# A Mamba block and eight gated experts on one chip: the first convolution moved off the weights, epsilon on GpSimd, and new orders of work

## The chip, the cores and the metric
One Trainium2 chip, all 8 of its cores. Each core runs the same program on its own 2 of the 16 sequences. The metric is the device time of the slowest core in microseconds (us), lower is better. Before the change the median of 3 runs is 165.05 us (164.8 to 166.18).

## What is computed
Per sequence `x` of 256 tokens with 128 features, in float32:

```python
x = x + mamba(layernorm(x) * g1 + b1)
h = layernorm(x) * g2 + b2
x = x_in + x + relu(h @ w1 + b1f) @ w2 + b2f ; x = layernorm(x)          # the block's end
x = layernorm(x + sum over 8 experts e of (silu(x @ Wg[e]) * (x @ Wu[e])) @ Wd[e])

# mamba: 256 inner channels, 16 states, 4 taps
xi, z = split(x @ in_proj.T)                  # 256 columns each
xc = silu(causal_conv4(xi) + conv_b)          # per channel
dt, B, C = split(xc @ x_proj.T);  dt = softplus(dt @ dt_proj.T + dt_b)
h_t = exp(dt_t * A) * h_(t-1) + dt_t * B_t * xc_t      # for each of the 16 states
y = (sum over states of h_t * C_t + D * xc) * silu(z);  out = y @ out_proj.T
```

## The kernel before
A core's two sequences are called chunk 0 and chunk 1. Channels lie on the 128 partitions, the two halves of the 256 inner channels (`t` = 0, 1) beside each other, so that a state's tile is 128x512. Every engine has one program, written by hand, and semaphores tie them.

**Front, chunk 0.** `norm1` (VectorE statistics, epsilon added by VectorE in `ln_stats`, power -0.5 on GpSimd in `rsqrt`, scaling on VectorE), a transpose by TensorE, `evac1` to `xnT`. In and out of that, TensorE spreads the convolution's weights over the partitions (`spread_rows`: a row of ones against the row `conv_row`, 2 matmuls of 512 columns), VectorE multiplies them into the input projection (`scale_taps`: 4 products of 128x256 make `wconv`), and `conv` then does projection and convolution in one: 4 matmuls per half, each against `xnT` shifted by one more token. `silu_x` makes `xc`, `x_proj` the rows of dt, B and C, `split_bc` brings them to `bc`, `dt_proj` and `softplus` make `dt`. `wake` is a run of matmuls on zeros that writes nothing of use.

**Scan stage.** For state n: ScalarE makes the decay (`direct`: 2 exponentials of 128x255 into one of four PSUM banks), GpSimd the input (`dbx`, "w n": `slots` from `u` and `b_rep`), VectorE scans (`scan`) and multiplies by C (`read`), TensorE adds the result to `ps_y` (`sum_y`) and spreads the rows of C (`spread_c`, "c q", for two states each). `b_rep` is filled by DMA (`load_b`, "b q") from the rows that `store_bc` wrote to memory. In among it ScalarE and TensorE do chunk 1's convolution, z, x_proj and dt_proj. States 16 to 31 are chunk 1's; their exponentials are set aside (`aside`) and brought later (`bring`), and 12 of their results are added on GpSimd (`add`, tile `chain`).

**Chunk 0's tail.** `gate`, `out_proj`, `norm2`, a transpose, the two-layer feed-forward (`ffn1`, `relu`, `ffn2`), `norm3`, a transpose, `x_hi` and `x_lo` (the two parts into which a float32 is split for fast matmuls).

**Experts.** 32 steps g (16 per chunk) on TensorE: `gates`, `ups`, and two steps later `down`. Between them stands chunk 1's own tail at places that the tables give. GpSimd and ScalarE split the experts' weights (`split_hi`, `split_lo`, `split_down`). At the end `norm4` and the store.

The order of everything that stands "beside" is set by the tables `PE_AT`, `DVE_AT`, `ACT_AT`, `POOL_AT`, `SP_AT`: a number is a place, below zero ahead of the first expert step (for TensorE and VectorE -40 + n is beside state n of chunk 0), from zero on the step g. `placed` sorts the names by it. An engine never goes past an instruction that waits.

The change touches `build`'s tables and the functions `spread_rows`, `conv`, `z`, `x_proj` (TensorE), `scale_taps`, `ln_stats`, `clean_ring`, `split_hi(0)` (VectorE), `silu_x` (ScalarE) and `rsqrt` (GpSimd).

## Time and profile before

| | |
|---|---|
| median of 3 runs | 165.05 us (164.8 to 166.18) |
| the profiled execution | 166.81 us, the span of its slowest core (core 5) 165.0 us; the other seven 161.8 to 163.3 us |
| TensorE busy | 141.1 us (85%) |
| VectorE, ScalarE, GpSimd busy | 111.9, 96.7, 92.1 us |
| DMA | 11.94 MB, mean 72 GB/s |

Engines in rows: PE is TensorE (PEld its weight loads), DVE VectorE, ACT ScalarE, POOL GpSimd, SP the queue that issues most DMAs. A row of the timeline gives start and length in us, engine, line, operation and tiles, "x n" for how many merged, and in brackets how long the engine had been idle and what ended that. Four matmuls in float32 are 8 records. One VectorE scan takes 1.2 us, a read 0.67 us. Stages on core 5: front to 22 us, scan stage to 53 us, chunk 0's tail to 70 us, experts to 160 us.

### The profile page before, as it was taken

What the parts mean: (1) busy time and instruction counts of PE and PEld (TensorE: products, weight loads), DVE (VectorE), ACT (ScalarE), POOL (GpSimd) and SP (SyncE); (2) the same over time, 40 slices, a digit from 0 to 9 for tenths busy, and PEclk for the clock granted to TensorE, in tenths of its full rate; (3) what the DMA queues carried; (4) which work ended last, traced back from release to release, by engine and by line L of the source; (5) the groups of instructions that cost most, each with busy time, mean ns of one, the idle gap of its engine ahead of it and who ended that gap; (6) DMA issues with size and microseconds to landing.
All of it is one profiled execution on the core that took longest, in us unless ns stands there. A gap on an engine that the chain in (4) does not pass through costs nothing.

```text
span 165.0 us, 2605 instructions; the slowest of 8 cores (161.8 to 165.0 us)
## 1 busy us (share of the span) xinstructions
PE 141.1 (85%) x851; PEld 114.6 (69%) x851; DVE 111.9 (68%) x203; ACT 96.7 (59%) x183; POOL 92.1 (56%) x82
## 2 busy tenths in 40 slices
PE   5999669886666959899997989999969999999980
PEld 3378465433323849698895976787849999999970
DVE  2452489999897980889999854281365568776632
ACT  4222799999999945676546750214345745555510
POOL 3110059999968987789999999860043601000001
PEclk9999999999999996999999999999987999999998
DMA  5870069902798068517000000000000000010001
GB/s 130 200 250 2 8 61 258 279 14 66 146 303 258 0 136 245 131 64 233 21 6 0 0 0 0 6 0 0 0 0 0 4 0 0 4 32 0 2 0 36
DMA packets 11508, 11.94 MB, mean 72 GB/s; under 512 B 1214, under 2 KB 7398, under 8 KB 11495
## 3 DMA queue, kind: packets, MB, share of 16 engines
q1 hardware_dynamic: 11205, 11.68, 26.8%
q8 instruction: 7, 0.11, 0.3%
q10 hardware_dynamic: 290, 0.09, 0.2%
q14 instruction: 6, 0.05, 0.1%
...
## 4 chain that ended last, share of the span: by engine, by line
issue 33%; PE 26%; POOL 18%; DVE 12%; ACT 7%; DMA 2%; POOLq 1%; DVEq 0%; ACTq 0%
POOL slots L1074 8%; POOL chain L1083 6%; DVE slots L895 5%; POOL w_lo L1099 3%; ACT ps_d L660 3%; DVE slots L904 3%; PE ps_d L349 2%; PE ps_d L367 2%; PE ps_d L475 2%; PE ps_d L479 2%; DMA sg<-conv_row 2%; PE ps_d L476 1%; PE ps_d L465 1%; PE ps_y L343 1%; POOL rstd L1058 1%
## 5 line engine op out<-in xcount | busy, mean ns | idle before, releaser
L1074 POOL TENSOR_TENSOR slots<-u,b_rep 128x512 f32<-128x512 f32 x31 | 38.9, 1276 | 12.5 <-DVE b_rep L888 11.9
L895 DVE TENSOR_TENSOR_SCAN slots<-ps_d,slots 128x512 f32<-128x512 f32 (+1 forms) x33 | 38.2, 1179 | 1.5 <-ACT ps_d L660 1.0
L1058 POOL TENSOR_TENSOR rstd<-ve,minus_half 128x2 f32<-128x2 f32 x8 | 5.6, 698 | 46.1 <-DVE ve L829 46.0
L475 PE MATMUL ps_d<-x_hi,w_lo 128*128 128x256 f32 x84 | 25.7, 306 | 1.5 <-ACT x_hi L698 0.7
L714 ACT ACTIVATE sg<-ps_d 128x512 f32<-128x512 f32 x21 | 12.5, 593 | 19.4 <-PE ps_d L479 19.4
L479 PE MATMUL ps_d<-x_lo,w_hi 128*128 128x256 f32 x84 | 23.6, 281 | 0.0
L476 PE MATMUL ps_d<-x_hi,w_hi 128*128 128x256 f32 x84 | 23.5, 279 | 0.0
L955 DVE TENSOR_TENSOR hm<-sg,ps_d 128x512 f32<-128x512 f32 x21 | 14.3, 681 | 8.8 <-PE ps_d L479 7.9
L1099 POOL TENSOR_TENSOR w_lo<-w_stage,w_hi 128x1024 fp32r<-128x1024 f32 x8 | 19.0, 2372 | 2.3 <-ACT w_hi L702 2.3
L425 PE MATMUL ps_y<-slots,ident 128*128 128x512 f32 x30 | 15.3, 607 | 5.7 <-DVE slots L904 5.7
L475 PEld LDWEIGHTS ps_d<-x_hi,w_lo 128*128 128x128 f32 x84 | 16.0, 190 | 3.5 <-issue 2.1
L904 DVE TENSOR_TENSOR slots<-slots,ps_c 128x512 f32<-128x512 f32 x25 | 16.2, 673 | 3.1 <-PE ps_c L399 3.1
L476 PEld LDWEIGHTS ps_d<-x_hi,w_hi 128*128 128x128 f32 x84 | 16.0, 191 | 0.6 <-issue 0.5
L479 PEld LDWEIGHTS ps_d<-x_lo,w_hi 128*128 128x128 f32 x84 | 15.9, 190 | 0.1
L1083 POOL TENSOR_TENSOR chain<-chain,slots 128x512 f32<-128x512 f32 x12 | 15.4, 1284 | 0.9 <-DVE slots L904 0.5
L660 ACT ACTIVATE ps_d<-dt,a_neg 128x255 f32<-128x255 f32 x36 | 14.9, 459 | 0.0
L1105 POOL TENSOR_TENSOR wd_lo<-w_down,wd_hi 128x512 fp32r<-128x512 f32 x8 | 10.5, 1333 | 7.1 <-ACT wd_hi L708 7.1
L518 PE MATMUL ps_f<-hm,w_down 128*128 128x256 f32 x56 | 14.4, 378 | 0.0
L475 PE MATMUL ps_c<-x_hi,w_lo 128*128 128x256 f32 x44 | 13.5, 307 | 0.1
L714 ACT ACTIVATE sg<-ps_c 128x512 f32<-128x512 f32 x11 | 6.5, 594 | 10.6 <-PE ps_c L479 10.6
L479 PE MATMUL ps_c<-x_lo,w_hi 128*128 128x256 f32 x44 | 12.6, 286 | 0.0
L476 PE MATMUL ps_c<-x_hi,w_hi 128*128 128x256 f32 x44 | 12.5, 283 | 0.0
...
## 6 DMA issues: line engine op xcount, KB each, us to landing
...
```

The source lines that it names most:

```text
L425: mm(ps_y[:, :], ident[:, :], slot(n), start=False, stop=False).then_inc(y_summed, 1)
L475: mm(dst[:, tile(i)], w_lo[:, e, part, f], x_hi[:, c, :], start=True, stop=False)
L476: mm(dst[:, tile(i)], w_hi[:, e, part, f], x_hi[:, c, :], start=False, stop=False)
L479: last = mm(dst[:, tile(i)], w_hi[:, e, part, f], x_lo[:, c, :], start=False, stop=True)
L518: last = mm(acc, w_down[:, e, f], hm[:, p % 2, t], start=False, stop=stop)
L660: last = fn(dst[:, t, 1:L], dt[:, c, t * L + 1:(t + 1) * L], ACT.Exp, scale=a_neg[:, t, n:n + 1])
L714: fn(sg[:, p % 2, :], gate_bank(g)[:, :], ACT.Silu).then_inc(silu_ready, 1)
L895: nc.vector.tensor_tensor_scan(slot(g)[:, at], decay(g)[:, at], slot(g)[:, at], 0.0, ALU.mult, ALU.add).then_inc(scanned, 1)
L904: tt(both(slot(g)), both(slot(g)), twice(bank[:, tile(n % 2)]), ALU.mult).then_inc(read_out, 1)
L1074: tt(both(slot(g)), both(u[:, c, :]), twice(b_rep[:, q % B_RING, tile(g % 2)]), ALU.mult).then_inc(w_ready, 1)
L1083: tt(chain[:, :], chain[:, :], slot(NS + n), ALU.add).then_inc(chained, 1)
L1099: tt(w_lo[:, e, :, :], w_stage[:, e % STAGE_RING, :, :], w_hi[:, e, :, :].bitcast(F32), ALU.subtract).then_inc(w_lo_made, 1)
```

## The change
- Chunk 0's and chunk 1's convolution no longer use weights multiplied by taps. `in_proj` projects first (1 matmul per half). For chunk 0's half 0, VectorE convolves (`convolve`: one product and three multiply-adds from PSUM into `acc`). For chunk 0's half 1 and for chunk 1, ScalarE copies the projection to `xin` (`copy_in`) and TensorE convolves by 4 matmuls per half with diagonal matrices of the taps (`tap_diag`), which ScalarE makes (`make_taps`, 4 copies of 128x128 for each half). `spread_rows`, `scale_taps`, the row `conv_row` and its DMA are gone.
- The first run of fillers is 20 matmuls where it was 8, and 6 behind the spread rows.
- Epsilon is added on GpSimd in `rsqrt`, ahead of the power, for all 8 norms.
- `split_hi(0)` moves from VectorE's front to ScalarE behind state 2; chunk 1's `copy_in` stands on ScalarE behind state 3, its `conv` on TensorE behind state 0.
- All tables but the rest of ScalarE's are new.

```diff
-            def scale_taps():
-                dve.wait_ge(win_loaded, DMA)
-                for k in range(TAPS):
-                    dve.wait_ge(rows_spread, k // 2 + 1)
-                    tt(wconv[:, k, :], win_sb[:, 0:DI], ps_d[k // 2][:, k % 2 * DI:k % 2 * DI + DI], ALU.mult).then_inc(wconv_made, 1)
+            def convolve(src):
+
+                dve.wait_ge(in_done, 2)
+                for k in reversed(range(TAPS)):
+                    late = TAPS - 1 - k
+                    if late == 0:
+                        ts(acc, src[:, 0:L], col("taps", k), None, ALU.mult).then_inc(acc_steps, 1)
+                    else:
+                        dve.wait_ge(acc_steps, late)
+                        nc.vector.scalar_tensor_tensor(acc[:, late:], src[:, 0:L - late], col("taps", k), acc[:, late:],
+                                                       ALU.mult, ALU.add).then_inc(acc_steps, 1)
...
+            def in_proj(c, t, dst):
+                pe.wait_ge(win_loaded, DMA)
                 pe.wait_ge(xnT_ready, c + 1)
-                if c == 1 and t == 0:
+                if c == 1:
 
                     pe.wait_ge(w_first, 1)
                     pe.wait_ge(b_copied[0], 1)
+                mm(dst, win_sb[:, blk(t)], xnT[:, c, TAPS - 1:], start=True, stop=True).then_inc(in_done, 1)
+
+            def conv(c, t, dst):
+                pe.wait_ge(xin_ready, c + 1)
+                pe.wait_ge(taps_made, NT * TAPS if t == 0 else TAPS)
                 for k in range(TAPS):
-                    since(pe, wconv_made, k + 1 if c == 0 and t == 0 else 0)
-                    last = mm(dst, wconv[:, k, blk(t)], xnT[:, c, k:k + L], start=(k == 0), stop=(k == TAPS - 1))
+                    last = mm(dst, tap_diag[:, t, k, :], xin[:, t, k:k + L], start=(k == 0), stop=(k == TAPS - 1))
...
             pe.wait_ge(zeroed, 1)
-            wake(8, ps_y)
-            spread_rows()
-            wake(6, ps_y)
+            wake(20, ps_y)
             turn1(0, ps_d[2])
             wake(4, ps_y)
-            conv(0, 0, ps_d[3][:, 0:L])
+            in_proj(0, 1, ps_d[1][:, 0:L])
+            in_proj(0, 0, ps_d[0][:, 0:L])
+            z(0, 0)
+            conv(0, 1, ps_d[1][:, 0:L])
+            z(0, 1)
             turn1(1, ps_d[2])
-            conv(0, 1, ps_c[0][:, 0:L])
-            z(0)
...
+            def make_taps(t):
+                for k in range(TAPS):
+                    fn(tap_diag[:, t, k, :], ident[:, :], ACT.Copy, scale=col("taps", t * TAPS + k)).then_inc(taps_made, 1)
...
+            make_taps(1)
             evac1(0, ps_d[2])
-            act.wait_ge(ident_made, 1)
+            copy_in(0, ps_d[1])
+            make_taps(0)
...
             def rsqrt(k, c):
                 pool.wait_ge(ln_var[k], c + 1)
+                nc.gpsimd.tensor_scalar(ve[:, k, c, :], mv[:, k, c, :, 1], EPS, None, ALU.add).then_inc(ln_eps[k], 1)
+                pool.wait_ge(ln_eps[k], c + 1)
...
-ACT_AT = {"split_hi 1": -34.5, "scale_x": -29.5, "aside 2": -26.5, "aside 3": -25.5, "aside 4": -24.5,
+ACT_AT = {"split_hi 0": -37.5, "copy_in 1": -36.5, "split_hi 1": -34.5, "scale_x": -29.5, "aside 2": -26.5,
...
```

**ScalarE at the start of chunk 0's scan stage.** `ps_d<-dt,a_neg` x2 is one state's decay, `w_hi` the split of an expert's weights, `hm<-ps_f` the copy of chunk 1's projection. Before, then after:

```order
L751 ACTIVATE b_rep<-ps_d 128x512
L754 ACTIVATE ps_d<-xnT 128x2
L660 ACTIVATE ps_d<-dt,a_neg 128x255 x8
L702 ACTIVATE w_hi<-w_stage 128x1024
L660 ACTIVATE ps_d<-dt,a_neg 128x255 x4
```

```order
L771 ACTIVATE b_rep<-ps_d 128x512
L774 ACTIVATE ps_d<-xnT 128x2
L678 ACTIVATE ps_d<-dt,a_neg 128x255 x2
L720 ACTIVATE w_hi<-w_stage 128x1024
L678 ACTIVATE ps_d<-dt,a_neg 128x255 x2
L656 ACTIVATE hm<-ps_f 128x2x256
L678 ACTIVATE ps_d<-dt,a_neg 128x255 x4
L720 ACTIVATE w_hi<-w_stage 128x1024
L678 ACTIVATE ps_d<-dt,a_neg 128x255 x4
```

Two instructions stand there that did not: a split of an expert's weights and the copy. Nothing of ScalarE's later work has moved.

**TensorE in the same stage.** `ps_y<-slots,ident` is one state's sum, `pick_r` rows a spread of C (`ps_c`). Before:

```order
L367 MATMUL ps_f<-xnT,wconv 128x256 x8
L422 MATMUL ps_y<-xc,diag_d 128x256 x2
L425 MATMUL ps_y<-slots,ident 128x512
L399 MATMUL ps_c<-bc,pick_r 128x256 x2
L425 MATMUL ps_y<-slots,ident 128x512
L399 MATMUL ps_c<-bc,pick_r 128x256 x2
```

After:

```order
L362 MATMUL ps_f<-xnT,win_sb 128x256 x2
L420 MATMUL ps_y<-xc,diag_d 128x256 x2
L423 MATMUL ps_y<-slots,ident 128x512
L397 MATMUL ps_c<-bc,pick_r 128x256 x2
L368 MATMUL ps_f<-hm,tap_diag 128x256 x8
L423 MATMUL ps_y<-slots,ident 128x512
L397 MATMUL ps_c<-bc,pick_r 128x256 x2
```

Chunk 1's convolution stood ahead of state 0's sum; now it stands behind it and behind a spread of C, and waits for ScalarE's copy.

**GpSimd up to chunk 0's second norm** (`rstd`). `slots` rows are states' inputs, `w_lo` rows splits of experts' weights. Before:

```order
L1074 TENSOR_TENSOR slots<-u,b_rep 128x512 x5
L1099 TENSOR_TENSOR w_lo<-w_stage,w_hi 128x1024
L1074 TENSOR_TENSOR slots<-u,b_rep 128x512 x5
L1099 TENSOR_TENSOR w_lo<-w_stage,w_hi 128x1024
L1074 TENSOR_TENSOR slots<-u,b_rep 128x512 x2
L1099 TENSOR_TENSOR w_lo<-w_stage,w_hi 128x1024
L1074 TENSOR_TENSOR slots<-u,b_rep 128x512 x3
L1099 TENSOR_TENSOR w_lo<-w_stage,w_hi 128x1024
L1074 TENSOR_TENSOR slots<-u,b_rep 128x512
L1089 TENSOR_TENSOR xb<-xf,b_rows 128x256 x2
L1074 TENSOR_TENSOR slots<-u,b_rep 128x512 x2
L1058 TENSOR_TENSOR rstd<-ve,minus_half 128x2
```

After:

```order
L1104 TENSOR_TENSOR slots<-u,b_rep 128x512 x10
L1129 TENSOR_TENSOR w_lo<-w_stage,w_hi 128x1024
L1104 TENSOR_TENSOR slots<-u,b_rep 128x512 x2
L1129 TENSOR_TENSOR w_lo<-w_stage,w_hi 128x1024
L1104 TENSOR_TENSOR slots<-u,b_rep 128x512 x3
L1129 TENSOR_TENSOR w_lo<-w_stage,w_hi 128x1024
L1104 TENSOR_TENSOR slots<-u,b_rep 128x512
L1119 TENSOR_TENSOR xb<-xf,b_rows 128x256 x2
L1104 TENSOR_TENSOR slots<-u,b_rep 128x512 x4
L1086 TENSOR_SCALAR ve<-mv 128x2
L1088 TENSOR_TENSOR rstd<-ve,minus_half 128x2
```

Ahead of the norm stand 20 inputs and 3 splits where 18 inputs and 4 splits stood, and the addition of epsilon.

## Rows read from the trace of the kernel before

**Rows 1.** Cores view: span and mean granted TensorE clock
```profile
core 1: 163.3 us, clock 0.990
core 2: 161.8 us, clock 0.975
```
**Rows 2.** Timeline of core 1: x_proj read out; x_hi of chunk 0, of chunk 1
```profile
17.38 0.42 DVE L872 CAST bc<-ps_c 104x256 fp32r<-104x256 f32 x1 [2.24 <-PE ps_c L383]
...
69.16 0.38 ACT L698 ACTIVATE x_hi<-ps_d 128x256 fp32r<-128x256 f32 x1 [1.33 <-PE ps_d L337]
...
121.28 0.38 ACT L698 ACTIVATE x_hi<-ps_d 128x256 fp32r<-128x256 f32 x1 [0.73 <-PE ps_d L337]
```
**Rows 3.** Timeline of core 2: the same three places
```profile
15.66 0.42 DVE L872 CAST bc<-ps_c 104x256 fp32r<-104x256 f32 x1 [2.24 <-PE ps_c L383]
...
66.05 0.38 ACT L698 ACTIVATE x_hi<-ps_d 128x256 fp32r<-128x256 f32 x1 [1.24 <-PE ps_d L337]
...
118.18 0.38 ACT L698 ACTIVATE x_hi<-ps_d 128x256 fp32r<-128x256 f32 x1 [0.73 <-PE ps_d L337]
```
**Rows 4.** Core 1 in windows; PE, PEld, DVE, ACT, POOL busy, clock, DMA, GB/s
```profile
60.00:64.00 4.00, 3.82 (x14) 3.39 (x15) 1.35 (x2) 2.04 (x5) 3.92 (x4) 0.63 1.00 240
```
**Rows 5.** Timeline of core 5, the front
```profile
1.06 1.89 PE L343 MATMUL ps_y<-idle 128*128 128x256 bf16 x8 [1.06 <-DVE idle L973]
...
3.92 3.75 PE L349 MATMUL ps_d<-sg,ones 1*128 1x512 f32 x4 [0.98 <-DMA sg<-conv_row]
...
5.06 0.60 DVE L834 TENSOR_SCALAR xn<-xf,mv,rstd 128x128 f32<-128x128 f32 x2 [0.83 <-POOL rstd L1058]
...
5.10 0.23 ACT L737 ACTIVATE a_neg<-a_exp_sb 128x32 f32<-128x32 f32 x1
...
10.15 3.63 PE L367 MATMUL ps_d<-xnT,wconv 128*128 128x256 f32 x8
...
13.83 1.89 PE L367 MATMUL ps_c<-xnT,wconv 128*128 128x256 f32 x8
```
**Rows 6.** Core 5 to 22 us, groups: busy us, mean ns | idle before
```profile
L854 DVE TENSOR_TENSOR wconv<-win_sb,ps_d 128x256 f32<-128x256 f32 x4 | 1.5, 418 | 1.3 <-PE ps_d L349 1.3
...
L741 ACT ACTIVATE diag_d<-ident,par 128x128 f32<-128x128 f32 x2 | 0.7, 388 | 0.0
...
L640 ACT ACTIVATE xnT<-ps_d,par 128x256 f32<-128x256 f32 x1 | 0.6, 566 | 4.2 <-PE ps_d L337 4.2
L848 DVE TENSOR_SCALAR xnT<-ps_d,par 128x256 f32<-128x256 f32 x1 | 0.5, 545 | 2.6 <-PE ps_d L337 2.6
...
L645 ACT ACTIVATE xc<-ps_d,par 128x256 f32<-128x256 f32 x1 | 0.5, 473 | 3.1 <-PE ps_d L367 3.1
```
**Rows 7.** Timeline of core 5, scan stage
```profile
22.97 0.57 ACT L751 ACTIVATE b_rep<-ps_d 128x512 f32<-128x512 f32 x1
...
26.93 1.04 ACT L702 ACTIVATE w_hi<-w_stage 128x1024 fp32r<-128x1024 f32 x1
...
42.54 1.22 DVE L895 TENSOR_TENSOR_SCAN slots<-ps_d,slots 128x512 f32<-128x512 f32 x1 [0.57 <-ACT ps_d L660]
```
**Rows 8.** Timeline of core 5, chunk 0's second norm
```profile
54.85 2.52 POOL L1074 TENSOR_TENSOR slots<-u,b_rep 128x512 f32<-128x512 f32 x2
...
56.10 1.29 DVE L829 TENSOR_SCALAR ve<-mv 128x2 f32<-128x2 f32 x1
...
57.47 0.70 POOL L1058 TENSOR_TENSOR rstd<-ve,minus_half 128x2 f32<-128x2 f32 x1
```
**Rows 9.** The page's costliest groups: busy us, mean ns | idle before
```profile
L1074 POOL TENSOR_TENSOR slots<-u,b_rep 128x512 f32<-128x512 f32 x31 | 38.9, 1276 | 12.5 <-DVE b_rep L888 11.9
...
L1099 POOL TENSOR_TENSOR w_lo<-w_stage,w_hi 128x1024 fp32r<-128x1024 f32 x8 | 19.0, 2372 | 2.3 <-ACT w_hi L702 2.3
...
L1083 POOL TENSOR_TENSOR chain<-chain,slots 128x512 f32<-128x512 f32 x12 | 15.4, 1284 | 0.9 <-DVE slots L904 0.5
```
**Rows 10.** Waits of TensorE from 69 us on: us in total, times, longest
```profile
PE ps_y L434 <- POOL chain L1083: 0.6, 1, 0.6
```

More of the change, by code:

```diff
@@ L25 @@
 PACKED = _at
-PE_AT = {"c 2": -39.4, "c 3": -39, "z 1": -36.4, "c 4": -34.7, "x_proj 1": -34.6, "dt_proj 1": -34, "c 5": -31.7,
[4 rows of a table removed]
-         "turn_y": 19.8}
-DVE_AT = {"split_bc 1": -36.7, "dt_x 1": -33.3, "scan 0": -8.6, "scan 1": -7.03, "read 0": -7, "read 1": -6.4,
[6 rows of a table removed]
-ACT_AT = {"split_hi 1": -34.5, "scale_x": -29.5, "aside 2": -26.5, "aside 3": -25.5, "aside 4": -24.5,
[6 rows of a table removed]
+PE_AT = {"c 2": -39.3, "conv 1": -39.2, "c 3": -38.4, "z 1": -38, "x_proj 1": -37.2, "c 4": -37, "dt_proj 1": -34.1,
[4 rows of a table added]
+         "turn_y": 19}
+DVE_AT = {"split_bc 1": -36.1, "dt_x 1": -33.7, "scan 0": -7.7, "scan 1": -7.05, "read 0": -7, "read 1": -6.999,
[6 rows of a table added]
+ACT_AT = {"split_hi 0": -37.5, "copy_in 1": -36.5, "split_hi 1": -34.5, "scale_x": -29.5, "aside 2": -26.5,
[6 rows of a table added]
           "split_down 1": 10, "split_down 2": 11, "split_down 3": 12, "turned_h": 13, "relu 0": 13.6, "relu 1": 13.7,
@@ L73, in placed, with build @@
         yield name, [int(n) for n in numbers]
-def build(nc, x, packed, conv_row, win, xproj, dtproj, wout, w1, w2, ffn_b2, wg, wu, wd, bc_dram, out):
+def build(nc, x, packed, win, xproj, dtproj, wout, w1, w2, ffn_b2, wg, wu, wd, bc_dram, out):
     NCH, L, DM = x.shape
@@ L163, in build @@
         sg = sb("sg", [P, 2, 2 * L])
-        conv_sb = sg[0:1, :, :].rearrange("p a b -> p (a b)")
         hm = sb("hm", [P, 2, 2 * L])
+        xin = hm.rearrange("p a b -> p (a b)")[:, 0:NT * (TAPS - 1 + L)].rearrange("p (t l) -> p t l", t=NT)
+        acc = y2[:, 0:L]
         res = xn
@@ L197, in build @@
         ln_var = [sem(f"ln_var{k}") for k in range(4)]
+        ln_eps = [sem(f"ln_eps{k}") for k in range(4)]
         ln_rstd = [sem(f"ln_rstd{k}") for k in range(4)]
@@ L343, in wake @@
                     mm(dst[:, 0:256], idle[:, 0:P], idle[:, :], start=True, stop=True)
-            def spread_rows():
-                pe.wait_ge(zeroed, 3)
-                pe.wait_ge(conv_loaded, DMA)
-                for k in range(2):
-                    mm(ps_d[k][:, :], ones[0:1, :], conv_sb[:, k * 512:(k + 1) * 512],
-                       start=True, stop=True).then_inc(rows_spread, 1)
             def turn1(c, dst):
@@ L380, in x_proj @@
                 since(pe, sz_ready, NCH * c)
-                for t in range(NT):
-                    pe.wait_ge(xc_ready, NT * c + t + 1)
-                    last = mm(dst[0:XP, 0:L], xproj_sb[:, t, :], xc[:, c, tile(t)], start=(t == 0), stop=(t == NT - 1))
+                for n, t in enumerate((1, 0) if c == 0 else (0, 1)):
+                    pe.wait_ge(xc_ready, NT * c + n + 1)
+                    last = mm(dst[0:XP, 0:L], xproj_sb[:, t, :], xc[:, c, tile(t)], start=(n == 0), stop=(n == NT - 1))
                 last.then_inc(xproj_done, 1)
@@ L590, in beside @@
                         turn4(ps_y)
-            conv(1, 0, ps_f[:, 0:L])
-            conv(1, 1, ps_f[:, L:2 * L])
+            for t in range(NT):
+                in_proj(1, t, ps_f[:, tile(t)])
             for n in range(NS):
@@ L823, in ln_stats @@
                 last.then_inc(ln_steps[k], 1)
-                dve.wait_ge(ln_steps[k], 2 * c + 1)
+                dve.wait_ge(ln_steps[k], c + 1)
                 for j in range(NJ):
                     last = nc.vector.bn_aggr(mv[:, k, c, j, :], stats[:, k, c, j, :])
-                last.then_inc(ln_steps[k], 1)
-                dve.wait_ge(ln_steps[k], 2 * c + 2)
-                ts(ve[:, k, c, :], mv[:, k, c, :, 1], EPS, None, ALU.add).then_inc(ln_var[k], 1)
+                last.then_inc(ln_var[k], 1)
             def ln_norm(k, c, dst, src):
@@ L1011, in beside @@
                         norm4_end(0, ps_y)
+                    if name == "split_hi":
+                        split_hi(*numbers)
                     if name == "split_bc":
```

73 lines of the change are left out of this document (43 added, 30 removed), and 60 rows, old and new, of tables (ACT_AT, DVE_AT, PE_AT, POOL_AT).

## The prediction
> **What bounds the kernel now.** I read the cores view first, then the same three places on two cores' timelines, because the cores differ by themselves and so show how a delay travels. In [rows 1] core 1 takes 163.3 us and core 2 161.8 us. On core 1 the first output of x_proj is read out at 17.38 us [rows 2], on core 2 at 15.66 us [rows 3]. From there both run like clockwork: 51.8 and 50.4 us to x_hi of chunk 0, 52.1 us on both from there to x_hi of chunk 1, then 42.0 and 43.6 us to the end. The 1.4 us in the first piece and the 1.6 us in the last are TensorE's clock: core 1 shows 0.63 as granted clock from 60 to 64 us [rows 4], the lower of its two levels (1.2 against 2.4 GHz) for most of that stretch, and core 2 falls once as well, but at the start of chunk 1's experts. Each of them pays once; core 5, the slowest here, pays at both places, and so has 165.0 us. The reader is to see that a core's time is the front plus constants: what the front loses is never caught up. The profiled execution took 166.81 us for a span of 165.0, that is 1.8 us around it. A core that pays once and has the slowest front gives 17.4 + 51.8 + 52.1 + 42.0 = 163.3, with 1.8 around it 165.1, which is the median of the runs shown (165.05). I make the sum against this case, not against the profiled core 5, whose second payment is 1.6 us above it.
>
> Why is the front long? In [rows 5] the first normed tile is there at 5.66 us, but TensorE is busy with the spread rows (3.75 us, from 3.92 on) and then fillers, and the convolution's 8 records start only at 10.15 and take 3.63 us where the same 8 take 1.89 us from 13.83 on. The clock row says 1.00 there all along, yet the same shape lasts twice as long: TensorE stood at 1.2 GHz until about 13.7 us on this core, and it got up only after the wide fillers behind the one-row matmuls.
>
> **The front, part by part.** Removed: spread rows 3.75 us, four products of 0.42 us (L854 in [rows 6]), 8 matmuls of the first convolution. New path, on core 5's clock:
> - Norm done at 5.7. I cost the epsilon on GpSimd at what VectorE's took: the trace has no GpSimd operation of this form. Bounds: nothing, and 0.7 us, the power on the same two columns [rows 8]; I take a value near the low end, because the same two columns cost VectorE 0.17 us and GpSimd's power is the heavier operation: 0.1 us in the sum over the norms on the path. At the upper bound it would be 0.5 us a norm.
> - ScalarE is free at 5.33 [rows 5]. It makes four diagonals first, 0.39 us each in [rows 6] with their starts 0.34 apart: 6.7. Evacuation 0.57: 7.3.
> - TensorE: 20 fillers at 1.89 / 8 us each from 1.06 end at 5.8 and hold nothing up. Projection of half 1: two records, 0.43 us at full clock: 7.8. The copy to xin 0.47 (as L645): 8.3. Meanwhile the other projection and half of z; then the convolution, 4 matmuls, 1.8: about 10.4. Two SiLU of 0.47: 11.3. x_proj 0.9: 12.3.
> - VectorE: second projection at 8.2, then one product 0.55 (L848) and three of 0.42 to 0.55 from PSUM with a wait on itself each, 10.2; then norm of chunk 1 0.6, the dt weights 0.7, its evacuation 0.55, cleaning 0.2: 12.3. The two arms end together, so neither has slack.
> With the clock low in the first two projections that is 12.7. For the slowest of eight cores I take **12.8** against 17.4: **-4.6**. Bounds: 12.2 and, with the clock low in the convolution too, 14.6.
>
> **What is given back in the scan stage: +1.4.** ScalarE gets a split of an expert's weights (1.04 us) and the copy of chunk 1's projection (0.57 us, as the 128x512 copy) ahead of state 4 [rows 7]. VectorE did that split in the front while it waited. ScalarE is full there: scan 11 already waits 0.57 us for its decay [rows 7]. So scan 11 comes 1.04 + 0.57 = 1.6 us later than the front would allow, less some 0.2 us of idle time in ScalarE: 1.4. Scans 2 to 10 are not touched, since their decays were made well ahead. Bounds: 0 (were the decays far ahead) and 1.6.
>
> **TensorE's convolution of chunk 1: 0.** On the old clock ScalarE is free at 23.5 and needs 3.3 us for four states up to 26.93 [rows 7], 0.82 a state. So the copy ends at 23.6 + 1.6 + 1.04 + 0.57, about 27.0, and the convolution of 2 x 1.89 us at 30.8. ScalarE asks for it behind four more states, another split and a table load of 1.3 us: 32.5. Queued behind it are the sums of states 1 and on, which free slots for GpSimd's inputs 9 and on, and the spread of C for states 6 and 7, wanted some 2 us later still. The cover is 1.7 us; beyond it every us of delay goes to xc, x_proj and scan 8.
>
> **The second norm: 0.** Before, VectorE's epsilon took 1.29 us instead of 0.17, to the end of a GpSimd product (54.85 + 2.52) [rows 8]; then the power at 57.47. Moving it to GpSimd frees VectorE, but the power still stands behind GpSimd's queue: two products more and one split less, 2 x 1.28 - 2.37 = +0.2 us [rows 9]. VectorE meanwhile does two scans, which end when rstd comes. So the 1.1 us that look free are not on the path. The Trainium skill, "SBUF — State Buffer", section "SBUF: two separate sides", has an exclusive lock of the ports that VectorE and GpSimd share, which the loser waits out for a whole instruction; by it alone the change would win 1.1 us, by the queue nothing. The trace agrees on the lock with its 1.29 us.
>
> **To the experts: +0.3.** One more spread of C (c 11) stands ahead of the first expert step and waits for the read of state 19, which VectorE does behind the third norm. Bounds 0 and 0.9 (0.67 for the read, 0.2 and more for the matmuls).
>
> **Experts with chunk 1's scans: 0.** From the third norm to the last add GpSimd has the same work: 7 inputs, 11 adds, 3 splits, 30.2 us, against 10, 10 and 2, 30.3 us [rows 9]. TensorE waits 0.6 us for it [rows 10], so they are level and both shift alike. VectorE enters the experts one read ahead, and has two scans, two reads and the gates in step 10, where it has to wait for TensorE's last sums in any case; that wait is their cover.
>
> **Chunk 1's norms: -0.3.** The residual now comes ahead of the power, under the statistics, and all four of ffn2's pieces stand together.
>
> Sum: -4.6 + 1.4 + 0.3 - 0.3 + 0.1 = -3.1 from 165.05: **161.9 us**, 1.9% faster.
>
> **Rivals.**
> 1. ScalarE's extra work hides: no +1.4 but 0 to 0.3, that is 160.5 to 160.8. For it: decays are made up to four states ahead. Against it: the wait of 0.57 us in [rows 7]. Chance 0.17.
> 2. Half is given back on GpSimd. The rows b 7 for states 14 and 15 are now issued behind store_bc 1 and the 512 KB of expert 3, and three more down weights go ahead of b 4. Every us that GpSimd then waits shows at the second norm, since 20 inputs stand ahead of it. Some 2 to 3 us: 163.5 to 164.9. Against it: the products stay three states ahead of the scans. Chance 0.17.
> 3. No gain, or slower: the clock. TensorE now idles between its first sums and chunk 1's convolution. If it falls to 1.2 GHz there, the convolution takes 3.7 us more and eats its cover of 1.7 (+2.0), and z, x_proj and dt_proj, 0.9 + 0.9 + 0.45 us at full clock, are on the path and double (+2.2): 161.9 + 4.2 = 166.1. It decides from +3.2 on, the forecast's whole gain. For it: TensorE falls in the trace wherever it waited in the tail [rows 4]. Against it: three steps would all have to fall into one such stretch, which on core 1 covers some 3 us by its 0.63 (4 us x 0.37 / 0.5). Chance 0.10. The Trainium skill, "TensorE: Matmul & The Clock Gate", section "HAM oscillation — how this bites in real kernels", says that gaps of waiting throttle the clock for the next piece of work; that speaks against this order, and I give it that chance and no more.
> 4. The new front doesn't do what it says: TensorE stays at 1.2 GHz through it, 14.6 instead of 12.8, 163.7. For it: in the old front it stayed low to 13.7 us. Against it: then most of that was the one-row matmuls. Chance 0.08.
>
> **How the numbers follow.** The forecast as summed has 0.48 (its own range 160.9 to 163.2). Rival 1 is faster by over 1% (below 163.4), rivals 2 and 4 mostly within 1%, rival 3 half and half. A difference under 1% is about what a measurement of this kernel can't tell from none. Faster 0.48 + 0.17 + a quarter of rivals 2 and 4 (0.06) and a little of the rest = 0.73; slower 0.07; within 1% 0.20. The range takes in rivals 1, 2 and 4: **159.8 to 164.8**.
>
> **What will show it.** The first read of x_proj by VectorE at 12.2 to 13 us on all cores, with little spread between them; the convolution's 8 records at 1.9 us; scan 11 waiting about 2 us for ScalarE; from x_proj to x_hi 53.1 us on a core that pays the clock once and 51.7 on one that does not; 52.1 and 42.0 us after that. GpSimd waiting for b_rep would speak for rival 2, records of 0.45 us and more at chunk 1's convolution for rival 3. The forecast is wrong if the pieces behind the front do not stay near 52 and 42 us.

## The result, and the profile after

The changed kernel takes 163.89 us (median of 20 runs, 162.5 to 165.82). The ratio to the kernel before is **0.9887, 95% interval [0.9859, 0.9916]**: 1.1% faster, where 1.9% was forecast. (The kernel before had a median of 166.13 in the same 20 pairs, since some of its runs were disturbed; the ratio leaves those out.) The time lies inside the range of 159.8 to 164.8, at the place that the prediction gave to a rival.

The cores view of the changed kernel, best and worst core of the profiled run (its time 163.85 us):
```profile
core 2: 157.9 us, clock 0.965
...
core 7: 162.1 us, clock 0.953
```
Before, the best and the slowest core were 3.2 us apart (161.8 and 165.0 us); here it is 4.2. Averaged over the runs that the ratios use, the mean core went from 162.1 to 162.3 us (by the chip) to 160.0, the slowest of eight from 163.3 to 163.9 us to 161.7. So a part of the gain is lost in the spread, and the metric is the slowest core.

I cut each core's span at five places, the prediction's and hT, and averaged over eight cores: two profiles of the kernel before (the second is run c2), three of the changed one (the others are runs c1 and c3). hT is the second norm's output, transposed for the feed-forward; x_hi is the block's output as the experts read it.

| piece, us | before | changed | difference | forecast |
|---|---|---|---|---|
| to the first read of x_proj | 16.74 | 12.78 | -4.0 | -4.6 |
| to hT of chunk 0 (scan stage, second norm) | 42.34 | 44.98 | +2.6 | +1.4 |
| to x_hi of chunk 0 | 8.97 | 9.18 | +0.2 | 0 |
| to hT of chunk 1 (experts, chunk 1's scans) | 42.57 | 41.39 | -1.2 | +0.3 |
| to x_hi of chunk 1 | 9.55 | 8.86 | -0.7 | -0.3 |
| to the end | 42.53 | 42.53 | 0 | 0 |

The forecast's +0.1 for the epsilon is not in a row of its own; its +0.3 is for c 11, which stands behind x_hi. The front gained less than forecast, the scan stage lost more, and the experts and chunk 1's norms gained what the forecast did not have.

**The front, core 0 of the changed kernel** (timeline: start, length, engine, line, operation, idle time before and its releaser):
```profile
1.04 3.79 PE L346 MATMUL ps_y<-idle 128*128 128x256 bf16 x20 [1.04 <-DVE dA L1003]
...
7.33 1.10 PE L362 MATMUL ps_d<-xnT,win_sb 128*128 128x256 f32 x4 [0.31 <-ACT xnT L641]
...
8.71 1.89 PE L368 MATMUL ps_d<-hm,tap_diag 128*128 128x256 f32 x8
...
12.42 0.42 DVE L899 CAST bc<-ps_c 104x256 fp32r<-104x256 f32 x1
```
This is the forecast path: the 8 records of the convolution take 1.89 us, where the first half in [rows 5] took 3.63, and the first read comes at 12.42 instead of 15.66 to 17.38 in [rows 2, 3]. The same rows on core 7:
```profile
1.04 4.45 PE L346 MATMUL ps_y<-idle 128*128 128x256 bf16 x20 [1.04 <-DVE dA L1003]
...
7.75 2.05 PE L362 MATMUL ps_d<-xnT,win_sb 128*128 128x256 f32 x4
...
10.44 1.89 PE L368 MATMUL ps_d<-hm,tap_diag 128*128 128x256 f32 x8
...
14.10 0.42 DVE L899 CAST bc<-ps_c 104x256 fp32r<-104x256 f32 x1 [0.24 <-PE ps_c L381]
```
The projection's 4 records take 2.05 instead of 1.10 us: TensorE is at the lower of its two levels, 1.2 GHz, there. (The clock row says 1.00 on this core, as the prediction reports it for the old front of [rows 5]; on core 3, where the same records take 2.04 us, it says 0.50.) In three profiles of the changed kernel five cores of 24 have the first read at 13.6 to 15.0 us, the other 19 at 12.1 to 12.7.

**The scan stage, core 4 of the changed kernel**, VectorE and GpSimd:
```profile
39.13 1.22 DVE L922 TENSOR_TENSOR_SCAN slots<-ps_d,slots 128x512 f32<-128x512 f32 x1 [1.75 <-ACT ps_d L678]
...
41.74 2.50 POOL L1104 TENSOR_TENSOR slots<-u,b_rep 128x512 f32<-128x512 f32 x2 [1.98 <-DMA b_rep<-bc_dram]
44.19 2.36 POOL L1129 TENSOR_TENSOR w_lo<-w_stage,w_hi 128x1024 fp32r<-128x1024 f32 x1
...
44.87 2.23 DVE L907 TENSOR_TENSOR u<-dt,xc 128x512 f32<-128x512 f32 x1
```
Scan 11 waits 1.75 us for ScalarE, against 0.57 in [rows 7]: 1.2 us more, where 1.4 was forecast. But there is a second thing. GpSimd waited for the rows b 7 before inputs 14 and 15, so its split of expert 2's weights (w_lo) starts at 44.19 and ends at 46.55. VectorE starts chunk 1's u at 44.87, and this product, 0.69 us in chunk 0, takes 2.23: it ends 0.55 us after the split. Its row shows no wait, only length. In the three profiles u takes over 1.0 us on 20 cores of 24, and 1.8 us on average over all 24. The Trainium skill, "SBUF — State Buffer", section "Who interferes with whom", has a VectorE instruction with two inputs in SBUF contend with a GpSimd instruction that reads SBUF, and whichever issues first blocks the other for the whole instruction; dt and xc both lie there, and the trace agrees.

On 22 of the 24 cores the second norm's scaling (`xn`) then stands behind VectorE's own scans, so what u loses is lost to hT. The other two, one of them core 1 here, show a second path:
```profile
44.48 0.68 DVE L907 TENSOR_TENSOR u<-dt,xc 128x512 f32<-128x512 f32 x1
...
44.55 2.83 POOL L1129 TENSOR_TENSOR w_lo<-w_stage,w_hi 128x1024 fp32r<-128x1024 f32 x1
...
55.91 0.73 DVE L854 TENSOR_SCALAR xn<-ps_d,mv,rstd 128x128 f32<-128x128 f32 x2 [1.53 <-POOL rstd L1088]
```
Here u came first and is short, and the split is the longer one (2.83 instead of 2.36 us). Yet the piece takes 45.10 us: GpSimd waited 2.84 us for b 7, its queue is late, and the norm waits 1.53 us for its power.

A long u can cost more than its length. TensorE's next sum waits about as long as u takes (2.14 us on core 7, 0.68 on core 2), and on 7 of the 15 cores with u at 1.9 us or more the last sums of chunk 0 then run at 1.2 GHz. Core 7 in windows:
```profile
52.00:54.00 2.00, 2.00 (x7) 1.60 (x6) 0.17 (x2) 2.00 (x6) 2.00 (x3) 0.50 0.91 314
```
On these cores hT comes 11.5 to 12.0 us behind u's end, on the 15 others of the 22 at 10.4. In the profiles of e1, e2, e10, e15 and e16 below, where u is short on most cores, the last sums keep the full clock on all 40; the wait was not tested by itself.

**The experts.** Waits of TensorE from x_hi of chunk 0 to hT of chunk 1 (us in total, times, longest), kernel before, core 0 of its second profile:
```profile
PE ps_y L399 <- DVE slots L904: 0.8, 1, 0.8
PE ps_y L434 <- POOL chain L1083: 0.6, 1, 0.6
PE ps_d L475 <- DVE hm L955: 0.4, 1, 0.4
PE ps_d L475 <- ACT sg L714: 0.4, 1, 0.4
PE ps_d L337 <- DVE xn L834: 0.2, 1, 0.2
```
Changed kernel, core 1, its second profile:
```profile
PE ps_d L473 <- DVE hm L982: 1.0, 1, 1.0
PE ps_d L473 <- ACT sg L732: 0.6, 1, 0.6
```
The wait for the chain, the only one that the prediction priced [rows 10], is gone, and so is one of 0.8 us ahead of a spread of C. 2.4 us of waits became 1.6. The spread c 11, which stood between expert matmuls, now stands ahead of the first of them, partly under ScalarE's x_hi: from x_hi to that matmul it is 0.72 us on the cores of the changed kernel, 0.53 before.

**The page's groups after the change**, GpSimd's products (39.0 us against 38.9 in [rows 9]) and its epsilon:
```profile
L1104 POOL TENSOR_TENSOR slots<-u,b_rep 128x512 f32<-128x512 f32 x31 | 39.0, 1278 | 14.4 <-DVE b_rep L915 10.1
...
L1086 POOL TENSOR_SCALAR ve<-mv 128x2 f32<-128x2 f32 x8 | 1.7, 217 | 42.1 <-DVE mv L848 42.1
```

### The profile page after: what moved, and what is told of

Read it like the earlier page. It is cut to its first block, busy times and chain, and to the rows that moved or that the text cites. A ratio compares the mean times of both kernels' runs of the same rounds, so it can differ in the third digit from the quotient of the medians.

```text
span 162.1 us, 2624 instructions; the slowest of 8 cores (157.9 to 162.1 us)
## 1 busy us (share of the span) xinstructions
PE 139.5 (86%) x853; PEld 116.1 (72%) x853; DVE 111.1 (69%) x194; ACT 100.8 (62%) x194; POOL 93.8 (58%) x90
## 4 chain that ended last, share of the span: by engine, by line
PE 50%; POOL 21%; DVE 10%; issue 8%; DMA 6%; ACT 1%; SPq 1%; POOLq 1%; DVEq 0%
POOL slots L1104 6%; POOL w_lo L1129 5%; DMA b_rep<-bc_dram 4%; POOL chain L1113 4%; PE ps_y L423 4%; PE ps_d L473 4%; PE ps_d L477 3%; PE ps_d L474 3%; POOL wd_lo L1135 3%; PE ps_f L514 2%; PE ps_f L513 2%; PE ps_f L512 2%; POOL rstd L1088 2%; PE ps_f L368 2%; DMA xf<-x 2%
## 5 line engine op out<-in xcount | busy, mean ns | idle before, releaser
L473 PE MATMUL ps_d<-x_hi,w_lo 128*128 128x256 f32 x84 | 25.2, 300 | 2.3 <-DVE hm L982 1.1
L1086 POOL TENSOR_SCALAR ve<-mv 128x2 f32<-128x2 f32 x8 | 1.7, 217 | 42.1 <-DVE mv L848 42.1
L423 PE MATMUL ps_y<-slots,ident 128*128 128x512 f32 x30 | 16.3, 642 | 4.6 <-DVE slots L931 4.6
L697 ACT ACTIVATE ps_d<-dA 128x512 f32<-128x512 f32 x14 | 8.3, 600 | 8.3 <-DVE slots L922 8.2
L982 DVE TENSOR_TENSOR hm<-sg,ps_c 128x512 f32<-128x512 f32 x11 | 7.5, 684 | 8.5 <-PE ps_c L477 6.9
```

The source lines that it names most:

```text
L423: mm(ps_y[:, :], ident[:, :], slot(n), start=False, stop=False).then_inc(y_summed, 1)
L473: mm(dst[:, tile(i)], w_lo[:, e, part, f], x_hi[:, c, :], start=True, stop=False)
L982: tt(hm[:, p % 2, :], sg[:, p % 2, :], up_bank(g)[:, :], ALU.mult).then_inc(hm_ready, 1)
```

## Experiments

Ratios are against the kernel before, run beside each kernel; "mean core" and "slowest core" are averages of the spans over the runs that the ratio uses. To be read beside them: changed kernel 159.8 to 160.0 and 161.6 to 161.7 us, kernel before 162.1 to 162.3 and 163.3 to 163.9.

### Is it GpSimd's split that holds u up?

Theory: b 7 comes late, the split slides to where VectorE wants u, and u pays for it. Edit e1, repeated as e15:
```diff
-"w 13": -41, "w 14": -25.2, "w 15": -15.5, "split_lo 2": -15.3, "w 16": -15,
+"w 13": -41, "split_lo 2": -25.3, "w 14": -25.2, "w 15": -15.5, "w 16": -15,
```


> The changed kernel with one entry of GpSimd's table moved: split_lo 2 goes from behind input 15 to ahead of input 14, into the wait for the rows b 7 (about 2 us of waiting on core 4). Theory: in the changed kernel this split runs (2.36 us from 44.2 us on) while VectorE forms u of chunk 1, and holds that product up from 0.68 to some 2.2 us on five cores. Then here u takes 0.68 to 0.7 us again on all cores, the piece from the first read of x_proj to hT of chunk 0 shrinks from 44.6 to about 43.4 us, and the kernel is 1.2 to 1.4 us faster than the changed one (about 162.6 us). Rival A: GpSimd's order does not matter there, the piece is set by ScalarE's wait at scan 11 alone: u short or not, the piece stays at 44.6. Rival B: the product behind the wait hits u instead, u takes about 1.3 us and 0.7 us of the gain are left.

Measured: u at 0.68 to 0.90 us on seven cores, 1.25 on one, and 43.2 to 44.2 us from the first read to hT, as expected. But the ratio was 0.9904 [0.986, 0.9947], no better than the changed kernel. Four cores of its profile have a late front (13.8 to 14.6 us), and what else took the gain is in the windows of core 4 (busy time of PE, PEld, DVE, ACT, POOL; granted clock; DMA share; GB/s):
```profile
84.00:88.00 4.00, 4.00 (x30) 3.78 (x30) 3.94 (x6) 2.48 (x4) 3.92 (x4) 0.93 0.01 4
88.00:92.00 4.00, 4.00 (x26) 3.72 (x25) 2.50 (x4) 2.70 (x4) 4.00 (x3) 0.81 0.01 2
92.00:96.00 4.00, 4.00 (x27) 3.80 (x26) 1.50 (x3) 1.28 (x3) 3.92 (x4) 0.81 0.00 0
96.00:100.00 4.00, 4.00 (x17) 2.63 (x16) 3.34 (x4) 0.95 (x2) 4.00 (x4) 0.81 0.00 0
```
TensorE is busy all the time and has 0.81 as granted clock. All eight cores show this stretch in the profiles of e1, e3, e4 and e6, which ran on one chip, and no core in those of the other kernels, on other chips. The piece from x_hi of chunk 0 to hT of chunk 1 took 42.6 to 42.7 us on cores 0 to 3 and 43.5 to 43.6 on cores 4 to 7, instead of 41.4. The Trainium skill, "TensorE: Matmul & The Clock Gate", section "Seeing it yourself", has a limit on current that takes a die to 13/16 of its clock under dense matmuls on three or more cores. The 0.81 agrees; on the other chips all eight cores have 1.00 at the same work, so there the measurement decides against it. So I repeated e1 beside the changed kernel (c3):

> The changed kernel with split_lo 2 ahead of input 14, once more, beside the changed kernel. The first run of it fell on a chip that lowered TensorE's clock in the experts, and the kernel was no faster than the changed one. Theory: that hid the gain; with the clock at 1.00 there the scan stage is 43.2 to 44.2 us, the experts' piece 41.4, and it is 1.2 to 1.5 us faster than the changed kernel beside it, by the mean over the cores and by the slowest. Rival: the gain was given back by something else, and the two are equal again.

Core 0 of e15, GpSimd and VectorE:
```profile
38.45 2.34 POOL L1129 TENSOR_TENSOR w_lo<-w_stage,w_hi 128x1024 fp32r<-128x1024 f32 x1
...
41.96 2.50 POOL L1104 TENSOR_TENSOR slots<-u,b_rep 128x512 f32<-128x512 f32 x2 [1.17 <-DMA b_rep<-bc_dram]
...
44.86 0.69 DVE L907 TENSOR_TENSOR u<-dt,xc 128x512 f32<-128x512 f32 x1
```
The split fills the wait, GpSimd is idle when u comes, and u takes 0.68 or 0.69 us on all eight cores. The mean core is 158.1 us against 159.8 of c3 beside it, the slowest 160.3 against 161.6; ratio 0.981 [0.975, 0.987], against 0.9893 [0.9823, 0.9963] for c3. The experts' piece is 41.4 in both. So moving the split is worth 1.7 us on the mean core (standard error 0.4) and 1.3 on the slowest (0.6). One core's piece to hT, at 44.8 us, is above the 44.2 that was expected.

e2 cures the cause and leaves GpSimd's order alone:
```diff
-"b 6": 7.6, "store_bc 1": 7.99, "expert 3": 8, "b 7": 8.1,
+"b 6": 7.6, "b 7": 7.98, "store_bc 1": 7.99, "expert 3": 8,
```


> The changed kernel with one entry of SyncE's table moved: the rows b 7 (B for states 14 and 15 of chunk 0) are asked for ahead of store_bc 1 and expert 3. Theory: GpSimd's wait of 1.3 to 3 us for these rows goes; inputs 14 and 15 and the split behind them then end before VectorE forms u of chunk 1, so u takes 0.69 us and the piece from the first read to hT of chunk 0 is 43.2 to 44.2 us where the changed kernel has 44 to 46: 1.2 us faster. Rival: the rows still come late, because other transfers are on the way, and GpSimd's split stays where VectorE wants u: no change, 163.5 us.

Core 5 of e2:
```profile
37.95 3.73 POOL L1104 TENSOR_TENSOR slots<-u,b_rep 128x512 f32<-128x512 f32 x3
41.63 2.37 POOL L1129 TENSOR_TENSOR w_lo<-w_stage,w_hi 128x1024 fp32r<-128x1024 f32 x1
...
44.56 0.68 DVE L907 TENSOR_TENSOR u<-dt,xc 128x512 f32<-128x512 f32 x1
```
No wait for the rows, the split ends at 44.00, u is free. Ratio 0.9741 [0.9646, 0.9835], mean core 158.0, slowest 159.6 us. u takes 0.68 us on seven cores and 0.97 on one. The piece to hT is 43.2 to 44.2 us on five cores, as expected; the other three have 44.8 to 44.9. On these chunk 1's convolution took 5.4 us instead of 3.7, and TensorE's granted clock was 0.50 from 44 to 48 us as well. Two different edits give a gain of like size, and both have in common the short u and, on all cores but one of e2, a GpSimd that is done with the split before u. They do not separate the two paths of core 4 and core 1 above: each edit ends both. In core 0 of e15 GpSimd still waits for b 7 and nothing is lost by it: the wait costs only by where it puts the split.

### What holds the front?

e8 and e9 change the number of fillers ahead of the first transposition:
```diff
-            wake(20, ps_y)
+            wake(8, ps_y)      # e9: wake(26, ps_y)
```


> The changed kernel with 8 instead of 20 matmuls of filler ahead of the first transposition. Theory: these fillers are what lets TensorE do the first projections and the convolution at 2.4 GHz; without 12 of them every core does them at 1.2 GHz, the 4 records of the projection take 2.0 us instead of 1.1 and the convolution up to 3.6 instead of 1.9, and the first read of x_proj comes at 14 to 15 us on all cores, where one to three of eight have it now: 1.5 to 2 us slower by the mean over the cores, 1 us or less by the slowest. Rival: the clock comes up by itself when the real work begins, the fillers buy nothing, first read 12.5 us.

Core 4 of e8:
```profile
1.04 1.89 PE L346 MATMUL ps_y<-idle 128*128 128x256 bf16 x8 [1.04 <-DVE dA L1003]
...
7.90 2.05 PE L362 MATMUL ps_d<-xnT,win_sb 128*128 128x256 f32 x4
...
10.59 2.96 PE L368 MATMUL ps_d<-hm,tap_diag 128*128 128x256 f32 x8
...
15.33 0.42 DVE L899 CAST bc<-ps_c 104x256 fp32r<-104x256 f32 x1 [0.25 <-PE ps_c L381]
```
First read at 13.5 to 15.6 us on all cores, 14.7 on average (12.6 in the changed kernel beside it), mean core 161.7, ratio 1.0009 [0.9984, 1.0033]. On the slowest core the loss is 1.7 us, where 1 or less was expected. Without these 12 small matmuls the whole change gains nothing on the slowest core, and 0.5 us on the mean one. This is rival 4 of the prediction, made to happen: 14.6 us was its number.

> The changed kernel with 26 instead of 20 matmuls of filler there, 0.11 us each at full clock, so that they end at 5.6 us, about when the first normed tile is ready, instead of at 4.8. Theory: the cores with a late front (14 to 15 us) are those on which TensorE stood idle for over a microsecond ahead of the first transposition or had not got to 2.4 GHz; six more close the gap, all cores have the first read at 12.4 to 12.9 us, and the slowest of eight is 1 to 1.5 us faster. Rival: the late fronts come from the arrival of x alone, some stay at 14 to 15 us and the time does not move, or the fillers delay the transposition by up to 0.5 us.

With 26 fillers the first read is at 12.0 to 12.8 us on all eight cores, as expected, but the slowest core is 161.3 us against 161.7 of the changed kernel beside it, within the scatter: ratio 0.9872 [0.9834, 0.991]. The size was wrong: the mean core has what it had (159.8 us), since only late fronts had something to gain. u was held up on all eight cores (1.6 to 2.7 us); how much of the front's gain that hid isn't shown by this run.

### Orders or code?

e3 (repeated as e14) is the changed code with the old orders of TensorE, VectorE, GpSimd and SyncE; e4 (repeated as e13) is the code before with the new orders of these four:
```diff
# e3: changed code
-PE_AT, DVE_AT, POOL_AT, SP_AT   (of the change)
+PE_AT, DVE_AT, POOL_AT, SP_AT   (of before, with "conv 1": -39.2, without add_x)
```


> The changed kernel's code (new front, epsilon on GpSimd, copy and convolution of chunk 1, split of expert 0 on ScalarE) with the old orders of TensorE, VectorE, GpSimd and SyncE. Theory: the front gains its 4 us or more (first read of x_proj near 12.5 us), and the 1.9 us that the changed kernel gains from x_hi of chunk 0 to x_hi of chunk 1 come from the orders, so that this piece is 52.1 us again here. In the scan stage the old orders were laid for a ScalarE with less to do: from the first read to hT 42.2 plus 1.4 at least. Together about 162 to 163.5 us. Rival A: the 1.9 us come from the code (epsilon on GpSimd, the sum of the residual placed by hand): the piece stays at 50.2 here. Rival B: without the new orders ScalarE's extra work hits harder, the scan stage gives back over 3 us and the kernel is at 165 us.

> The kernel before, its front and its epsilon untouched, with the new orders of TensorE, VectorE, GpSimd and SyncE. Theory: the first read of x_proj stays at 15.7 to 17.5 us, the scan stage stays within 1 us of 42.2 us since ScalarE has nothing more to do, and the piece between the two x_hi is 50.2 us in place of 52.1: 163 to 164 us, some 1 to 2 us faster than before. Rival A: the 1.9 us come from the code, the piece is 52.1, and the kernel is at 165 us. Rival B: the collision of u with GpSimd's split shows here too, 1.4 us in the scan stage.

e3: ratio 0.9887 [0.9847, 0.9928], the same as the changed kernel's on other chips. e4: 1.0209 [1.0132, 1.0286], slower. Both on the chip with the lowered clock, so the experts' piece told nothing; both were repeated.

> The changed kernel's code with the old orders of those four engines, once more, beside the changed kernel. Theory: at a clock of 1.00 in the experts the two pieces are 42.7 and 9.67 us as in the kernel before with epsilon on GpSimd, and the whole is within 1 us of the changed kernel, since what the old orders lose there (2.0 us) they win in the scan stage (43.5 against 45 us from the first read to hT). Rival: the first piece is 41.4 us here too.

> The kernel before with the new orders of TensorE, VectorE, GpSimd and SyncE (its front and epsilon untouched), once more, beside the changed kernel. The first run of it fell on a chip that lowered TensorE's clock in the experts. Theory: the 1.2 us between x_hi of chunk 0 and hT of chunk 1 come from these orders together (TensorE's alone made this piece longer, 44.5 us); at a clock of 1.00 in the experts this piece is 41.2 to 41.4 us here, and hT to x_hi 8.7. Rival: they need the changed code too (the residual's sum placed by hand, epsilon on GpSimd), and the piece is 42.3 to 42.6 us as before.

Means over eight cores, us:

| piece | before | e14, code | e13, orders | changed, both |
|---|---|---|---|---|
| first read | 16.7 | 13.0 | 16.4 | 12.8 |
| to hT of chunk 0 | 42.3 | 44.7 | 44.5 | 45.0 |
| x_hi of chunk 0 to hT of chunk 1 | 42.6 | 42.7 | 41.1 | 41.4 |
| to x_hi of chunk 1 | 9.55 | 9.66 | 8.74 | 8.86 |

The front is the code's, the 1.9 us behind x_hi of chunk 0 are the orders', and the scan stage loses over 2 us by either alone (44.7 in e14, where 43.5 was expected). In e14 x_proj of chunk 1 is read late, on average 20.7 us behind the first read, where it was 18.5 and 19.0 in the two profiles of the kernel before. In e13 u takes 1.1 to 2.7 us on five cores; the other three are at 43.4 to 44.4. On two of these the second norm waits 0.88 us for GpSimd's power, where it waited for nothing before: GpSimd's queue again, with two more inputs in it. The third stays unexplained. e13 as a whole is slower than before, 1.005 [1.0031, 1.0069], and e4 may be more so by its lowered clock; for e14 no ratio is given.

e11 gives the kernel before only TensorE's new order, from c 9 on.

> The kernel before with one thing of the change: TensorE's order from the last states of chunk 0 on (c 9 to c 15, the sums, out_proj, the two halves of the feed-forward). All other engines keep their old orders. Theory: the 1.2 us from x_hi of chunk 0 to hT of chunk 1 and the 0.7 us from there to x_hi of chunk 1 are TensorE's: its waits of 0.8 us for a read ahead of a spread of C and of 0.6 us for the chain's last add go, and the second product of the feed-forward stands in one piece; so 41.4 and 8.85 us here, the rest as before, the kernel 1.9 us faster than before: 163.2 us. Rival: in the first of the two pieces TensorE waits for what GpSimd and VectorE do, whose orders are the old ones here; then 42.6 us stay, and only the 0.7 us come: 164.4 us.

Waits of TensorE on core 1 of e11, from 68 to 113 us, about x_hi of chunk 0 to hT of chunk 1:
```profile
PE ps_d L475 <- DVE hm L955: 1.6, 1, 1.6
PE ps_c L399 <- DVE slots L904: 1.3, 1, 1.3
PE ps_d L337 <- DVE xn L834: 0.6, 1, 0.6
PE ps_y L399 <- DVE slots L904: 0.3, 1, 0.3
```
To x_hi of chunk 1 it is 8.75 us, 0.8 less than before: the 0.7 us are TensorE's order alone, with the epsilon 0.12 dearer. But the piece before grew to 43.3 to 44.9 us: TensorE's spreads of C, placed earlier, now wait for reads that VectorE's old order does late. On core 0, which kept its clock, that costs 0.8 us (43.3); on the other seven TensorE's granted clock fell to 0.50 to 0.57 somewhere between 68 and 74 us, behind these waits, and they have 44.2 to 44.9. So the 1.2 us need another engine's new order as well; which, no run shows. No ratio is given for e11; the pieces stand.

### The epsilon alone

e5 is the kernel before with `EPS` added on GpSimd:
```diff
-ts(ve[:, k, c, :], mv[:, k, c, :, 1], EPS, None, ALU.add)              # VectorE
+nc.gpsimd.tensor_scalar(ve[:, k, c, :], mv[:, k, c, :, 1], EPS, None, ALU.add)
```


> The kernel before with only the epsilon moved from VectorE to GpSimd. Theory: nothing in the second norm, since the power stands behind GpSimd's queue in either case, and 0.1 us more at each norm on the path (0.22 us on GpSimd with its gap in place of 0.17 on VectorE); the same 165 us within 0.3. Rival: VectorE is freed of the 1.1 us that its epsilon loses there to GpSimd's product, and hT of chunk 0 comes 1 us earlier, 41.2 instead of 42.2 us behind the first read.

Core 0 of e5, the second norm:
```profile
53.83 2.50 POOL L1075 TENSOR_TENSOR slots<-u,b_rep 128x512 f32<-128x512 f32 x2
56.30 0.21 POOL L1057 TENSOR_SCALAR ve<-mv 128x2 f32<-128x2 f32 x1
56.60 0.71 POOL L1059 TENSOR_TENSOR rstd<-ve,minus_half 128x2 f32<-128x2 f32 x1
```
Ratio 1.0003 [0.997, 1.0037]. The 1.29 us of [rows 8] are gone, and hT of chunk 0 comes at 42.2 us as before, on seven cores of eight: the power stood behind GpSimd's queue all along (the eighth core has 43.9). Each of the two later pieces with a norm is 0.12 us longer (42.69 and 9.67 against 42.57 and 9.55).

### ScalarE's share

e6 takes expert 0's split off ScalarE:
```diff
-ACT_AT = {"split_hi 0": -37.5, "copy_in 1": -36.5,
+ACT_AT = {"copy_in 1": -36.5,
             split_bc(0, ps_c[1])
+            split_hi(0)        # VectorE
             dt_x(0)
```


> The changed kernel with the split of expert 0's weights back on VectorE (0.68 us there), now behind the three reads of x_proj, where VectorE waits 1.25 us for dt, and ScalarE without it. Theory: the wait at scan 11 for ScalarE's decay falls from 1.75 us to about 0.7 (it was put down to 1.04 us of this split and 0.57 of the copy), and as much comes off the piece from the first read of x_proj to hT of chunk 0: 44.6 to about 43.6 us, the kernel 1 us faster than the changed one. Rival: another wait takes its place (GpSimd's inputs 14 and 15, or u behind GpSimd's split), scan 11 waits less but the piece stays at 44.6.

The rival came true and more: chunk 1's SiLU is 0.8 to 1.0 us earlier, but on seven cores u takes 1.1 to 2.9 us (its start, up to 0.9 us earlier, meets GpSimd's split as well or more), and the ratio is 0.9975 [0.9929, 1.0022], where e1 and e3 beside it have 0.9904 and 0.9887. The changed kernel itself did not run on that chip.

### Together

e10: e1's move and 26 fillers. e12: that and e6's. e16: e10 and e2's move.

> The changed kernel with two edits together: split_lo 2 ahead of input 14 on GpSimd, and 26 instead of 20 matmuls of filler in the front. Theory: the first read of x_proj at 12.0 to 12.9 us on all cores (as with the 26 fillers alone), and u of chunk 1 at 0.68 us with 43.2 to 43.8 us from the first read to hT of chunk 0 (as with the moved split alone), against 44.1 to 46.2 in the changed kernel. With the experts at 50.2 us, as long as the chip does not lower TensorE's clock in them, the mean core is 158 us and the slowest 159.5 to 160: 161.5 us, 2.2% faster than before. Rival: the shorter piece is given back behind it, in the experts or by the clock, and the kernel stays at 163 us.

> The same two edits, and expert 0's split on VectorE behind the reads of x_proj instead of on ScalarE. In the run with that edit alone, chunk 1's silu came 0.93 us earlier, but u of chunk 1 only on one core of eight by as much, on the others 0.15 us, since TensorE did z of chunk 1 behind a sum that waited for VectorE. Theory: 0.2 us off the piece from the first read to hT on most cores, 0.9 on some: 43.0 us, the kernel 0 to 0.3 us faster than with the two edits. Rival: ScalarE's wait at scan 11 is what sets this piece, and it falls by 1 us to 42.2 on all cores.

> The kernel with the moved split and 26 fillers, and b 7 early as well. With the two edits u still took 1.5 to 1.6 us on two cores of eight, behind an input of GpSimd that had waited for these rows. Theory: u at 0.69 us on all cores, 43.2 us to hT on those that do not pay for the clock, 0.2 us faster than with the two edits by the mean over the cores (158.1), nothing by the slowest. Rival: the earlier rows push back other transfers and something else waits; slower by 0.5 us or more.

| | ratio, 95% | mean core | slowest core |
|---|---|---|---|
| e10 | 0.9739 [0.9717, 0.9761] | 158.1 | 159.2 |
| e12 | 0.974 [0.9678, 0.9802] | 157.6 | 159.4 |
| e16 | 0.9728 [0.9635, 0.9822] | 157.7 | 159.1 |

All are 2.6 to 2.7% faster than before, and by the ratios about 1.5% faster than the changed kernel, which ran on other chips; among the three no difference can be measured. In e10 u still took 1.5 and 1.6 us on two cores, where 0.68 was expected on all. In e16 u takes 0.68 to 0.81 us on all cores and the slowest core of its profile is 158.2 us. In e12 core 0 reaches hT 42.26 us behind the first read, the 42.2 of the kernel before; the others need 42.9 to 44.7. So ScalarE's share can be had back, but its gain is not there on the slowest core; u takes 1.1 to 1.5 us on four cores again.

One price is left in e16 and e15: chunk 1's convolution. Cores 0 and 5 of e15:
```profile
22.14 3.72 PE L368 MATMUL ps_f<-hm,tap_diag 128*128 128x256 f32 x16 [0.32 <-ACT hm L656]
...
23.02 4.93 PE L368 MATMUL ps_f<-hm,tap_diag 128*128 128x256 f32 x16
```
Core 5 in windows:
```profile
22.00:24.00 2.00, 2.00 (x6) 1.30 (x6) 2.00 (x3) 2.00 (x6) 1.19 (x1) 0.50 0.94 300
```
Where TensorE is at 1.2 GHz as it starts, chunk 1's x_proj is read 19.65 us behind the first read instead of 18.65.

## Why the prediction was right or wrong

- **The front, -4.6 from 17.4 to 12.8.** Right for a core at full clock (12.1 to 12.7). The step that failed is "For the slowest of eight cores I take 12.8": one or two cores in eight have 13.6 to 15.0. The bound of 14.6 stood in the prediction as rival 4, for all cores or none; it happens core by core, and the slowest of eight finds it. e8 and e9 show that the fillers decide it.
- **Scan stage, +1.4.** ScalarE's part was near: without the collision (e15, e2, cores at full clock) the piece is 43.2 us, 1.0 above before. The step that failed is that the sum has nothing but ScalarE for this stage. Measured is +2.6. It is rival 2's cause, b 7 behind store_bc 1 and expert 3, and its price (163.5 to 164.9; measured 163.89; by its own "2 to 3 us" on 161.9 it would be 163.9 to 164.9). Its path, GpSimd late at the second norm, is found on 2 cores of 24. On 20 others it is one that the prediction did not have: VectorE's u held up by a split that had slid over it, on 7 of them with TensorE's clock on top. The prediction read [rows 8], where a GpSimd product stretched a small VectorE operation to 1.29 us from the 0.17 that it takes elsewhere, cited the rule, and used it for the one place it knew, instead of asking what else could meet so.
- **TensorE's convolution of chunk 1, 0.** Right at full clock (3.72 us against a forecast of 3.8). Rival 3 (+4.2) occurs on some cores, and costs 1.0: of its three steps only the convolution falls into the slow stretch.
- **Second norm, 0; epsilon, +0.1.** Right for the queue: e5 shows no change there. The epsilon was priced at 0.1 for all norms on the path, and is 0.12 in each of the two later pieces. The decision for the queue against the freed 1.1 us held.
- **c 11 ahead of the experts, +0.3.** Near: +0.2 from x_hi to the first expert matmul. As the spread left the place behind, the piece as a whole doesn't show it.
- **Experts, 0.** Wrong: with c 11's +0.3 the piece was forecast 0.3 longer, and it is 1.2 shorter. The step that failed is "TensorE waits 0.6 us for it [rows 10], so they are level and both shift alike". It looked at GpSimd's sum of work and one wait, and left out TensorE's other 1.8 us of waits, which a new order can also remove. e13 and e14 show that the orders did it, e11 that TensorE's alone does not.
- **Chunk 1's norms, -0.3.** Mis-sized: -0.7, by TensorE's order alone (e11).
- **The pieces stay near 52 and 42 us.** The last did (42.5); the one between the two x_hi came to 50.2, so by its own test the forecast was wrong there.

On the mean of the profiled cores the misses, +0.6 in the front, +1.2 in the scan stage, +0.2 to x_hi, -1.5 in the experts, -0.4 in chunk 1's norms and -0.1 for the epsilon, cancel: -3.0 us, where -3.1 was forecast. That is luck, and it didn't reach the metric. In the runs of c1 and c3, each against the kernel before beside it, the mean core gained 2.3 to 2.5 us and the slowest 1.6 to 1.7, since its distance to the mean core grew from 1.1 to 1.6 us to 1.7 to 2.0: late fronts, held-up u and a fallen clock hit some cores and not others.
